# Attention score stacks widened to all 128 rows, score biases added by TensorE up to pair 4

### What is the reference?

```python
# attention: 16 heads of 16 channels, bias of shape (1, 16, 128, 128)
q, k, v = layernorm(x) @ q_w.T + q_b, ctx @ k_w.T + k_b, ctx @ v_w.T + v_b
attn = einsum('bhqd,bhkd->bhqk', q, k) * 16 ** -0.5 + bias
attn = where(mask[:, None, None, :], -inf, attn)
probs = where(mask, 0, softmax(attn))
probs = probs / maximum(probs.sum(-1, keepdims=True), 1e-6)
x = x + tanh(g_xattn) * (heads_joined(probs @ v) @ o_w.T + o_b)
# two shared experts and the best two of eight routed experts, gated units with 512 hidden channels
x = x + tanh(g_ffn) * moe(layernorm(x))
```

### What does the change do?

Three things change together. The row of the maxima moves from 49 to 127; the stacks are filled with zeros at the start (two by GpSimd, four by VectorE), the constant rows are sent behind the clears, and the matmuls run over 127 (`scores`) and 128 (`scores_t`) rows. ScalarE copies score biases only for pairs from 5 on; before that every score bank gets its bias from a matmul. In VectorE's setup the statistics of x from row 8 on move behind the key projection's low parts, and clears stand in the old place.

```diff
-ROW_MASK, ROW_MAX = 48, 49
+ROW_MASK, ROW_MAX = 48, P - 1
...
-        const_row = prob_lo[3].rearrange("p a b -> p (a b)").rearrange("p (a b) -> p a b", a=2)
+        const_row = hlo[0].rearrange("p (a b) -> p a b", a=2)
...
+        COPIED_FROM = 5
+
         def copied_bias(n):
-            return n >= 7 and n % 2
+            return n >= 8 * COPIED_FROM and n % 2
...
+            def const_rows_of(b):
+                if b < 2:
+                    sp.wait_ge(cleared, 2 * b + 2)
+                else:
+                    sp.wait_ge(cleared_last, 2)
+                for t, at, k, ready in ((KS, ROW_MAX, 1, ks_in), (QS, ROW_MASK, 0, qs_in)):
+                    sp.dma_start(t[b][at:at + 1], const_row[0:1, k, :].unsqueeze(1).to_broadcast([1, NH, 2 * S]))\
+                        .then_inc(ready[b], 16)
...
                 sp.wait_ge(k_out, 16 * n + 16)
+                if n < 3:
+                    const_rows_of(b)
...
-            sp.wait_ge(const_rows, 2)
-            for t, at, k in [(t, ROW_MASK, 0) for t in QS] + [(t, ROW_MAX, 1) for t in KS]:
-                sp.dma_start(t[at:at + 1], const_row[0:1, k, :].unsqueeze(1).to_broadcast([1, NH, 2 * S]))\
-                    .then_inc(rows_const, 16)
...
             pool.wait_ge(setup_dve, 4)
+            for t in (KS[2], QS[2]):
+                G.memset(flat(t).bitcast(F32), 0.0).then_inc(cleared_last, 1)
             route_constants()
...
-            set_score_bias(0, 7)
...
-                if i + 1 < NPAIR:
+                if COPIED_FROM <= i + 1 < NPAIR:
                     set_score_bias(i + 1, 1)
...
                 if copied_bias(8 * i + n):
-                    pe.wait_ge(score_bias_set, (8 * i + n - 7) // 2 + 1)
+                    pe.wait_ge(score_bias_set, (8 * (i - COPIED_FROM) + n) // 2 + 1)
                 else:
                     mm(bank[:, :], ident16[:, :], bq_f[:, bass.ts(k, 512)], start=True, stop=False, skip_group_check=True)
                 for h in range(QUAD):
-                    last = mm(bank[:, bass.ts(h, S)], QS[i % 3][0:ROW_MASK + 1, QUAD * k + h, bass.ts(b, S)],
-                              KS[i % 3][0:ROW_MASK + 1, QUAD * k + h, bass.ts(b, S)], start=False, stop=True,
+                    last = mm(bank[:, bass.ts(h, S)], QS[i % 3][0:ROW_MAX, QUAD * k + h, bass.ts(b, S)],
+                              KS[i % 3][0:ROW_MAX, QUAD * k + h, bass.ts(b, S)], start=False, stop=True,
                               skip_group_check=True)
...
+            def clear_stack(t):
+                V.memset(flat(t).bitcast(F32), 0.0).then_inc(cleared, 1)
...
+            clear_stack(KS[0])
+            clear_stack(QS[0])
             x_stats(0, 4)
...
-            x_stats(8, 5)
+            clear_stack(KS[1])
             v_low(0)
             xn_low(1)
+            clear_stack(QS[1])
             k_low(1)
-            x_stats(13, 3)
+            x_stats(8, 8)
```

More of the change, by code:

```diff
@@ L201, in build @@
         const_rows = sem("const_rows")
-        rows_const = sem("rows_const")
+        cleared = sem("cleared")
+        cleared_last = sem("cleared_last")
         idents = sem("idents")
@@ L501, in _ @@
             sp.wait_ge(mask_out, 16)
-            sp.wait_ge(rows_const, 16 * 6)
+            sp.wait_ge(const_rows, 2)
             stack_keys(0)
@@ L1105, in scores @@
                 if n == 0:
-                    pe.wait_ge(qs_in[i % 3], 48 * (i // 3 + 1))
-                    pe.wait_ge(ks_in[i % 3], 64 * (i // 3 + 1))
+                    pe.wait_ge(qs_in[i % 3], 48 * (i // 3 + 1) + 16)
+                    pe.wait_ge(ks_in[i % 3], 64 * (i // 3 + 1) + 16)
                 bank = bank_s(8 * i + n)
```

### What does the profiler show before the change?

How to read it: one execution, slowest core, us unless ns; L and a number is a source line. 1 busy time by engine, 2 the same in 40 slices (tenths; PEclk the granted TensorE clock), 3 DMA queues, 4 the chain that set the end, 5 groups by cost and what they waited for, 6 DMA issues and landing times.

```text
span 949.2 us, 24695 instructions
## 1 busy us (share of the span) xinstructions
PE 880.0 (93%) x9090; PEld 723.4 (76%) x9091; DVE 546.6 (58%) x1223; ACT 478.0 (50%) x892; POOL 412.7 (43%) x425
## 2 busy tenths in 40 slices
PE   4768899999999999899789999999999999999994
PEld 3446657777777777667678888889999999999973
DVE  4636775676766676665668666564444444444431
ACT  4657787878787887766323332423332233233221
POOL 3135554555555554455205777203333333333332
PEclk9857778999999999998989999999999999999998
DMA  7875645444444332102304767643334443333332
GB/s 235 182 198 158 158 114 113 125 125 121 116 115 125 91 74 59 30 13 70 111 1 152 251 234 255 196 165 63 63 66 67 67 65 57 62 63 65 52 52 23
DMA packets 101063, 103.20 MB, mean 109 GB/s; under 512 B 9168, under 2 KB 91696, under 8 KB 100976
## 3 DMA queue, kind: packets, MB, share of 16 engines
q1 hardware_dynamic: 79808, 66.82, 26.8%
q0 software_dynamic: 16096, 28.75, 14.5%
q10 hardware_dynamic: 5072, 6.43, 2.3%
HBM read 56.26 MB, written 45.52 MB: 107 GB/s over the span
## 4 chain that ended last, share of the span: by engine, by line
PE 84%; DMA 6%; DVE 3%; issue 2%; ACT 2%; SPq 1%; POOL 0%; ACTq 0%; POOLq 0%
PE bank L1446 9%; PE bank L1447 9%; PE bank L1448 9%; PE bank L1487 4%; PE bank L1489 4%; PE bank L1490 4%; PE bank L1118 4%; PE bank L1066 4%; PE bank L1143 4%; PE bank L1245 3%; PE bank L1185 3%; PE bank L1247 2%; PE bank L1246 2%; PE bank L1100 2%; PE bank L1159 2%
## 5 line engine op out<-in xcount | busy, mean ns | idle before, releaser
L1446 PE MATMUL bank<-arena 128*128 128x256 f16 x800 | 218.7, 273 | 5.4 <-DVE arena L1886 5.4
L1447 PE MATMUL bank<-arena 128*128 128x256 f16 x800 | 218.7, 273 | 0.0
L1448 PE MATMUL bank<-arena 128*128 128x256 f16 x800 | 218.7, 273 | 0.0
L745 POOL DMA_INDIRECT out<-arena x71 | 110.2, 1553 | 231.1 <-ACT arena L1021 215.5
L627 POOL TENSOR_TENSOR arena<-arena 128x512 f16<-128x512 f32 x128 | 136.6, 1067 | 134.2 <-ACT arena L834 133.6
L1904 DVE TENSOR_TENSOR arena<-arena,bank 128x512 f32<-128x512 f32 x107 | 73.5, 687 | 164.5 <-PE bank L1448 143.7
L1033 ACT ACTIVATE arena<-bank 128x512 f32<-128x512 f32 x107 | 63.9, 598 | 197.7 <-PE bank L1448 188.7
L1623 DVE TENSOR_REDUCE arena<-bank 128x4 f32<-128x512 f32 x128 | 88.1, 689 | 111.1 <-PE bank L1118 110.8
L1487 PE MATMUL bank<-arena 128*128 (+1 forms) x400 | 109.0, 273 | 0.0
L1489 PE MATMUL bank<-arena 128*128 (+1 forms) x400 | 109.0, 273 | 0.0
L1490 PE MATMUL bank<-arena 128*128 (+1 forms) x400 | 109.0, 273 | 0.0
(11 more groups left out here) (209 smaller groups left out, 2024.9 us busy)
## 6 DMA issues: line engine op xcount, KB each, us to landing
stage<-wall SPq DMA_DIRECT2D x22, 512.0 KB, 4.3
xslots<-pad_row POOLq DMA_DIRECT2D x10, 1040.0 KB, 6.9
arena<-xslots SPq DMA_DIRECT2D x32, 260.0 KB, 3.2
arena<-xrows SPq DMA_DIRECT2D x25, 256.0 KB, 4.2
arena<-k_scr SPq DMA_DIRECT2D x48, 128.0 KB, 4.0
arena<-q_scr SPq DMA_DIRECT2D x48, 128.0 KB, 5.3
arena<-ctxT SPq DMA_DIRECT2D x16, 256.0 KB, 3.5
k_scr<-arena SPq DMA_DIRECT2D x16, 256.0 KB, 2.6
```

What stands on the lines that cost most here:

```text
L745: G.indirect_dma_start(out, bass.IndirectOffsetOnAxis(ap=tile_id[:, t, w:w + 1], axis=0), ysb[p][:, w, :], None, compute_op=ALU.add).then_ ...
L1446: mm(o, hi, xh[1 + p][:, c, :], start=(c == 0), stop=False)
L1447: mm(o, hi, xl[1 + p][:, c, :], start=False, stop=False)
L1448: last = mm(o, lo, xh[1 + p][:, c, :], start=False, stop=(c == C - 1))
```

### How fast was the old version?

| what | value |
| --- | --- |
| median of 3 runs | 952.66 us (950.79 to 953.34) |
| the profiled execution, its span | 950.94 us, 949.2 us |
| TensorE matmul (PE) busy | 880.0 us, 93% |
| VectorE (DVE) busy | 546.6 us, 58% |
| ScalarE (ACT) busy | 478.0 us, 50% |
| GpSimd (POOL) busy | 412.7 us, 43% |
| chain that ended last, by engine | PE 84%, DMA 6%, DVE 3%, issue 2%, ACT 2% |
| ScalarE's score bias copies in 60 to 240 us (line 828) | 29, 17.2 us busy |
| granted TensorE clock, 60 to 100 us and 100 to 145 us | 0.68 and 0.76 |
| granted TensorE clock, 190 to 380 us | 1.00 |

### Faster or slower?

New time over old: 0.9655, so faster.

The changed kernel takes 919.43 us (median of 4 runs, 916.39 to 921.26) against 951.79 us of the kernel before in the same comparison: a ratio of 0.9655, 95% interval 0.9621 to 0.969.

The account below looks back on a forecast made before the run. It took TensorE, in order and held up by others, to bound the first 150 us. Gains of 6.4, 8.2 and 2 us less 6.6 us for added matmuls made about 10 us: 943 us, range 931 to 953.

Parts of the forecast that it names:

- From pair 5 on nothing changes: Loop from pair 5 on: no gain, as the clock is full and a matmul streams the same columns.
- the sum: Predicted gain: 6.4 us waits, 8.2 us clock, 2 us setup, less 6.6 us added matmuls; together about 10 us.
- The wait for ScalarE's copies: Pairs 1 to 3: TensorE's wait for ScalarE's bias copy goes, 3 x 2.15 = 6.4 us gained.
- The prediction's way to a kernel that is not faster: project_out still waits for ScalarE's queue behind the weight chunk, clock falls; 953 us; chances: within 0.3% 0.16, slower 0.08.
- The added bias matmuls: Up to pair 4: 17 bias matmuls replace copies, 0.39 us each at full clock, costing 6.6 us.
- The clock: Pairs 1 to 3: half of some 11 us at half clock per pair avoided, giving back 3 x 2.75 = 8.2 us.
- The twelve matmuls that the prediction took as its example: Line 1185 in pair 1: 2.72 us after the clock fell, against 1.31 us in pair 4 at full clock.
- The setup: Before the loop: key projection no longer behind statistics waiting for the 8.40 us load of x; 2 us gained, clears allowed for.
- the direction: Whole kernel: faster, with chance 0.76.

### Why was the prediction wrong?

**The main cause of the gain is the number of rows.** With 63 and 64 rows and all else of the change in place the kernel took 950.69 us against 952.01 us before (ratio 0.9991); with 65 and 66 rows it took 921.41 us (0.9645), the time of the changed kernel. Before the change, each step between a matmul on 49 or 50 rows and one on 128 rows cost TensorE about 0.10 us: the next weights were loaded only some 0.1 us after the running matmul had streamed, and not under it. Above 64 rows that cost is gone: 0.10 us was lost per step at 49, 50, 63 and 64 rows, none at 65, 66, 127 and 128, and none between 49 and 50. Why the engine loses this time, no run shows. The page "TensorEngine Tiling (Array Packing)" of the Trainium skill, section "Key Properties", says that a change of the tiling mode drains TensorE, and its section "Available Configurations" lists modes of 64 rows and of 128 rows. The border found here fits that, if a matmul over at most 64 rows runs in a 64-row mode; no run here shows the mode itself.

**The step that failed: "From pair 5 on nothing changes: the clock is full there and a matmul streams the same columns".** The loop's turns 4 to 14, in which the scores from pair 5 on are made (between the tenth and the last time that ScalarE writes the row of maxima), went from 277.67 to 256.81 us, 20.9 us that the sum did not hold. With 63 and 64 rows they took 279.82 us, with 65 and 66 rows 256.67 us. The streaming is indeed the same; the time between the groups is not. A group's own duration, 0.39 us in both kernels, doesn't show it; the distance from a group's start to the next one's start does (0.31 to 0.33 us before, 0.22 us after). "TensorE is busy" hid the rest: in two whole pairs at full clock it was busy for 50.92 of 51.02 us before, with some 63 x 0.10 = 6.3 us of these gaps inside.

**The gain per pair is smaller than the gaps.** The same two pairs lost 5.77 us of TensorE's busy time (50.92 to 45.15) but only 3.67 us of their length (51.02 to 47.35). The remaining 2.10 us became waits: TensorE, idle for 0.10 us before, is idle for 2.20 us after, 1.4 us of it for VectorE and 0.7 us for one of ScalarE's copies, which were hidden behind it until then. Of the chain that ended last, VectorE now holds 11%, against 3% before.

**The wait for ScalarE's copies, 6.4 us predicted: gone from pairs 1 to 3, but worth at most a few us.** The sum took three waits of 2.15 us. The trace before has 2.15, 2.11 and 0.65 us there, 4.9 us in all; the second and third:

```profile
111.88 0.38 PE L1118 MATMUL bank<-arena 49*128 49x128 f16 x4 [2.11 <-ACT bank L828]
130.97 0.38 PE L1118 MATMUL bank<-arena 49*128 49x128 f16 x4 [0.65 <-ACT bank L828]
```

After the change waits for VectorE took their place, 1.69 us in pair 1 against 0.37 us there before. The prediction's way to a kernel that is not faster also had the wait move, but behind ScalarE's queue. In turns 0 to 3 as a whole (from the first to the tenth maxima row) TensorE's idle time did not fall: 116.62 - 97.14 = 19.5 us before, 102.39 - 76.01 = 26.4 us after. With the wider stacks and the copies put back the kernel took 924.68 us (0.9682), which doesn't differ beyond the intervals from the change as a whole (0.9655, from 0.9621 to 0.969).

**The added bias matmuls, 6.6 us of cost predicted: too much.** The sum took 0.39 us each, the duration in the profile, of which the next matmul overlaps a part. After the change the matmul behind one starts 0.23 us later (84.72 to 84.95 us, at full clock), which makes 17 x 0.23 = 3.9 us, an estimate from this distance.

**The clock, 8.2 us predicted: it rose, but is not shown as a cause of the gain.** In the loop's turns 2 and 3 the granted clock was 0.73 before and 0.95 after, but 0.86 in the profile with 63 and 64 rows, where the timed runs gained nothing, and 0.83 with 65 and 66 rows, which gained it all. The twelve matmuls that the prediction took as its example, the output projection's, took 2.72 us in each of pairs 1 to 3 before; after the change they took 2.58, 2.34 and 1.47 us, and with 63 and 64 rows 2.66, 2.72 and 1.47 us. Turns 0 to 3 gained 14.2 us in the two profiles; how these are shared between the rows, the copies and the clock stays open. With the copies put back the profile shows 7.2 us of gain there, with 63 and 64 rows 9.0 us, and with 65 and 66 rows 8.0 us, so single profiles of kernels with the same time differ by some 6 us in this part.

**The setup, 2 us predicted: nothing.** The maxima row was first written at 39.39 us after 39.69 us, and in the three variants of the changed kernel (63 and 64 rows, 65 and 66 rows, copies put back) at 39.87, 41.69 and 44.06 us. The wait for the load of x left VectorE's path (10.1 us before, 0.5 us after), but two clears of 1.76 us each and all eight statistics (2.63 us) now stand ahead of the second pair's queries.

**What held:** the direction, and that a matmul over 127 or 128 rows streams no longer than over 49 or 50, so the added rows cost TensorE nothing.

### What carries over to other kernels?

Where matmuls over 64 rows or fewer alternate with matmuls over all rows, look at the distances between starts of neighbouring groups: here every step between them cost 0.10 us, some 63 times in two pairs of batches, and padding the operands with zero rows to 65 or more took it away at no cost in streaming. A busy share of 99.8% didn't exclude such gaps here, since the ends that the profile gives matmuls cover them. For the same reason the price of an added matmul is the distance to the next start and not its duration. And when a stage is freed of such gaps, the next engine's waits take back part of it: here 2.10 of 5.77 us.

### What was not expected of the hardware?

- The step is sharp: a group of four matmuls at full clock took 0.33 us from its start to the next group's with 64 rows, and 0.22 us with 66 rows; the kernels took 950.69 and 921.41 us.
- Steps between 49 and 50 rows, or between 127 and 128, cost nothing (0.22 us for 0.213 us of streaming).
- The granted clock of single stretches (0.83 with 66 rows, 0.95 with 128 rows in turns 2 and 3) differed between kernels whose times were the same; whether rows above 65 raise it is open.
